# Decoder with self, cross and two local attention blocks: wide scores as four row tiles in four banks, four sets of buffers, a new order of steps

## The diff under test

The wide scores of self and cross attention become, for each stage, eight products of 32 rows and 256 columns: two for each of four row groups, into the sample's four banks, with neighbours in different row groups and banks. The keys are laid out for two heads in each row group, not four. A quad is now made of the heads of one row group, and all four quads of a stage are scored in one step. The masks of a stage are written ahead of its score products. In the local layers, scores and attend alternate between the halves of the rows and columns. Quad j keeps bank j from scores to transposes, and has its own buffers for probabilities, transposes, maxima, sums and reciprocals; the waits for the quad two before are gone. The squares and rotated halves of the local layers reuse two of these buffers each. The two loads of the self attention weights are issued from ScalarE's queue, a table is loaded there at the start, the warming matmuls are 12 in place of 5, and both samples follow a new order of steps in which each step is named for its sample.

```diff
+WARMING = 12
...
+    0; 1: self values; 0: maximum 0 0, maximum 0 1; 1: project self; 0: exponentials 0 0, maximum 0 2, maximum 0 3,
+    row sums 0 0; 1: transpose context; 0: normalise probabilities 0 0; 1: self keys, self queries, read context; 0:
+    exponentials 0 1; 1: scores 0; 0: exponentials 0 2, row sums 0 1, normalise probabilities 0 1, exponentials 0 3,
+    row sums 0 2; 1: maximum 0 0; 0: normalise probabilities 0 2, transposes 0 0; 1: maximum 0 1; 0: transposes 0 1;
...
-                ("qT", [P, KT, P]), ("wide", [P, 2, KT, QUAD * P]),
-                ("qTl", [P, IT, P]), ("kTl", [P, IT, P]),
+                ("qT", [P, KT, P]), ("kT", [P, KT, 2, P]), ("kTc", [P, KT, 2, P]),
+                ("ra", [P, 2, INNER]), ("qTl", [P, IT, P]), ("kTl", [P, IT, P]),
                 ("V", [P, 2, D]), ("Vc", [P, 2, D]), ("Vl", [P, INNER]),
-                ("oT", [P, IT, P]), ("sq", [P, 2, INNER]),
+                ("oT", [P, IT, P]),
                 ("ss", [P, 2, HEADS]), ("rn", [P, 2, HEADS])):
             m[name] = sb(f"{name}_{s}", shape)
         for name, shape in (("probs", [P, QUAD, P]), ("pT", [P, QUAD, P]),
-                            ("negmax", [P, QUAD]), ("rsum", [P, QUAD]), ("rec", [P, QUAD]), ("gate", [P, P])):
-            m[name] = [sb(f"{name}{i}_{s}", shape) for i in range(2)]
-
-        m["kT"], m["kTc"] = (m.wide[:, i].rearrange("p t (h c) -> p t h c", c=P) for i in range(2))
-        m["ra"], m["rb"] = (m.wide[:, i] for i in range(2))
+                            ("negmax", [P, QUAD]), ("rsum", [P, QUAD]), ("rec", [P, QUAD])):
+            m[name] = [sb(f"{name}{i}_{s}", shape) for i in range(QUAD)]
+        m["gate"] = [sb(f"gate{i}_{s}", [P, P]) for i in range(2)]
+        m["sq"], m["rb"] = ([t[:].rearrange("p h c -> p (h c)") for t in of[2:]] for of in (m.probs, m.pT))
+
...
+        m["banks"] = (m.S[0], m.S[1], m.T, m.O)
...
-            sp.dma_start(w_self[:, :, 0:2 * D], a["w_self"][:, :, 0:2 * D]).then_inc(ld_self, 16)
-            sp.dma_start(w_self[:, :, 2 * D:], a["w_self"][:, :, 2 * D:]).then_inc(ld_self_v, 16)
+            sp.dma_start(b_cols[:], a["b_cols"]).then_inc(ld_biases, 16)
...
-            def scores(m, phase, j):
-                (wide_scores if phase <= CROSS else local_scores)(phase, m, j, BEFORE[phase] + j)
-
-            def wide_scores(phase, m, j, i):
-
-                if j == 0:
-                    pe.wait_ge(m.s_qT_ready, (1, 1 + KT)[phase])
-                    if phase == SELF:
-                        pe.wait_ge(m.s_v_ready, 2)
-                    else:
-                        pe.wait_ge(m.s_vc_ready, 2)
-                if phase == SELF and j < KT:
-                    pe.wait_ge(m.s_kT_ready, (1, KT)[j])
-                if j >= 2:
-                    pe.wait_ge(m.s_probs_ready, i - 1)
-                add_mask(phase, m, i)
-                t, row = divmod(j * QUAD * QK_DIM, P)
-                rows, keys = slice(row, row + QUAD * QK_DIM), m.kT if phase == SELF else m.kTc
-                pe.matmul(m.S[i % 2][:], m.qT[rows, t, :], keys[rows, t].rearrange("p h c -> p (h c)"),
-                          start=phase == CROSS, stop=True).then_inc(m.s_scores, 1)
-
-            def add_mask(phase, m, i):
-
-                if phase != CROSS:
-                    pe.wait_ge(mask_set, 2)
-                    pe.matmul(m.S[i % 2][:], ident_16[:], mask_16[:].unsqueeze(1).broadcast_to([P, QUAD, P]),
+            def add_masks(m, phase):
+
+                pe.wait_ge(mask_set, 2)
+                for j in range(QUADS[phase]):
+                    pe.matmul(m.banks[j][:], ident_16[:], mask_16[:].unsqueeze(1).broadcast_to([P, QUAD, P]),
                               start=True, stop=False)
 
-            def local_scores(phase, m, j, i):
-
-                if j == 0:
-                    pe.wait_ge(m.s_qT_ready, 1 + KT + phase - CROSS)
-                    pe.wait_ge(m.s_kT_ready, KT + phase - CROSS)
-                add_mask(phase, m, i)
-                rows = slice(j * DH, (j + 1) * DH)
+            def scores(m, phase):
+                (wide_scores if phase <= CROSS else local_scores)(phase, m)
+
+            def wide_scores(phase, m):
+
+                if phase == SELF:
+                    pe.wait_ge(m.s_qT_ready, 1)
+                    pe.wait_ge(m.s_kT_ready, 1)
+                    pe.wait_ge(m.s_v_ready, 2)
+                    pe.wait_ge(m.s_cT_ready, 1)
+                    add_masks(m, phase)
+                else:
+                    pe.wait_ge(m.s_qT_ready, 1 + KT)
+                    pe.wait_ge(m.s_xT_ready, 2)
+                    pe.wait_ge(m.s_kc_ready, KT)
+                    pe.wait_ge(m.s_vc_ready, 2)
+                keys = m.kT if phase == SELF else m.kTc
+                for t in range(KT):
+                    for g in range(QUAD):
+                        rows = slice(g * GROUP, (g + 1) * GROUP)
+                        last = pe.matmul(m.banks[g][:, t * 2 * P:(t + 1) * 2 * P], m.qT[rows, t, :],
+                                         keys[rows, t].rearrange("p h c -> p (h c)"), start=phase == CROSS,
+                                         stop=phase == CROSS or t == KT - 1)
+                        if t == KT - 1:
+                            last.then_inc(m.s_scores, 1)
+
+            def local_scores(phase, m):
+
+                pe.wait_ge(m.s_qT_ready, 1 + KT + phase - CROSS)
+                pe.wait_ge(m.s_kT_ready, phase - CROSS + 1)
+                add_masks(m, phase)
                 for t in range(IT):
-                    last = pe.matmul(m.S[i % 2][:, t * P:(t + 1) * P], m.qTl[rows, t, :], m.kTl[rows, t, :],
-                                     start=False, stop=t == IT - 1)
-                last.then_inc(m.s_scores, 1)
+                    for j in range(2):
+                        rows = slice(j * DH, (j + 1) * DH)
+                        last = pe.matmul(m.S[j][:, t * P:(t + 1) * P], m.qTl[rows, t, :], m.kTl[rows, t, :],
+                                         start=False, stop=t == IT - 1)
+                        if t == IT - 1:
+                            last.then_inc(m.s_scores, 1)
 
             def transpose_probs(m, phase, j):
-                i = BEFORE[phase] + j
-                if i:
-                    pe.wait_ge(m.s_pT_ready, i)
-                pe.wait_ge(m.s_normed, i + 1)
+                pe.wait_ge(m.s_normed, BEFORE[phase] + j + 1)
                 for h in range(QUAD):
-                    last = pe.transpose(m.T[:, h * P:(h + 1) * P], m.probs[i % 2][:, h, :], ident[:])
+                    last = pe.transpose(m.banks[j][:, h * P:(h + 1) * P], m.probs[j][:, h, :], ident[:])
                 last.then_inc(m.s_pT_bank, 1)
 
-            def attend_pairs(phase, m, j, i):
-
-                if j == 0:
-                    if phase == SELF:
-                        pe.wait_ge(m.s_cT_ready, 1)
-                    else:
-                        pe.wait_ge(m.s_vc_ready, 2)
-                pe.wait_ge(m.s_pT_ready, i + 1)
+            def attend_pairs(phase, m, j):
+
+                pe.wait_ge(m.s_pT_ready, BEFORE[phase] + j + 1)
                 values = m.V if phase == SELF else m.Vc
-                t = j * QUAD // TILE_HEADS
-                for pair in range(QUAD // 2):
-                    row = (j * QUAD * QK_DIM + pair * PAIR) % P
+                rows = slice(j * GROUP, (j + 1) * GROUP)
+                for t in range(KT):
                     for e in range(2):
-                        last = pe.matmul(m.O[row:row + PAIR, t * P:(t + 1) * P], values[:, e, t * P + row:t * P + row + PAIR],
-                                         m.pT[i % 2][:, 2 * pair + e, :], start=e == 0, stop=e == 1)
+                        last = pe.matmul(m.S[0][rows, t * P:(t + 1) * P], values[:, e, t * P:(t + 1) * P][:, rows],
+                                         m.pT[j][:, 2 * t + e, :], start=e == 0, stop=e == 1)
                 last.then_inc(m.s_av_bank, 1)
 
-            def attend_local(phase, m, j, i):
-                if j == 0:
-                    pe.wait_ge(m.s_v_ready, 1 + phase)
-                pe.wait_ge(m.s_pT_ready, i + 1)
+            def attend_local(phase, m):
+                pe.wait_ge(m.s_v_ready, 1 + phase)
+                pe.wait_ge(m.s_pT_ready, BEFORE[phase] + QUADS[phase])
                 for t in range(IT):
-                    h = 2 * t + j
-                    last = pe.matmul(m.O[j * DH:(j + 1) * DH, t * P:(t + 1) * P], m.Vl[:, h * DH:(h + 1) * DH],
-                                     m.pT[i % 2][:, t, :], start=True, stop=True)
+                    for j in range(2):
+                        h = 2 * t + j
+                        last = pe.matmul(m.O[j * DH:(j + 1) * DH, t * P:(t + 1) * P], m.Vl[:, h * DH:(h + 1) * DH],
+                                         m.pT[j][:, t, :], start=True, stop=True)
                 last.then_inc(m.s_av_bank, 1)
 
-            def attend(m, phase, j):
```

(119 more changed lines are left out.)

105 lines of the change are left out of this document (82 added, 23 removed), and 7 rows, old and new, of the table TURNS.

## The computation

```python
# self attention: 16 heads of 16, causal
Q = jnp.einsum('bsd,hkd->bhsk', x, WQ)          # K and V alike
scores = jnp.einsum('bhqd,bhkd->bhqk', Q, K) / math.sqrt(d_k)
scores = jnp.where(causal, scores, -jnp.inf)
probs = jax.nn.softmax(scores, axis=-1)
attn = jnp.einsum('bhqk,bhkv->bhqv', probs, V)
...
# cross attention: 16 heads of 16, no mask, with biases
# two local layers: 8 heads of 64, causal within the one window of 128
q = l2norm(q) * qs
k = l2norm(k) * ksc
q, k = rotary_xpos(q, k)
o = local_attention(q, k, v)
x = x + o @ wo
...
h = a * jax.nn.gelu(g, approximate=False)
x = x + h @ w2 + b2
...
x = x + _L0_attn_ref(_layernorm(x, axis=-1), ...)
x = x + _L0_xattn_ref(_layernorm(x, axis=-1), ctx_1024, ctx_1024, ...)
x = x + _L0_ffn_ref(_layernorm(x, axis=-1), ...)
```

## Where the time went without the edit

| what | before |
|---|---|
| time, median of three runs | 183.94 us |
| span of the profiled execution (slowest core, core 2) | 185.8 us |
| spans of the eight cores in it | 173.9 to 185.8 us |
| TensorE (PE) busy | 161.6 us, 87% |
| VectorE (DVE) busy | 92.5 us, 50% |
| ScalarE (ACT) busy | 73.9 us, 40% |
| GpSimd (POOL) busy | 65.8 us, 35% |
| moved by DMA | 12.39 MB |

### Its profile

The page is one execution under the profiler, slowest core; times in us unless marked ns, Lnnn a source line. Parts: engine busy times, 40 slices in busy tenths (PEclk is TensorE's granted clock), DMA queues, the critical chain, the costliest instruction groups (busy, mean ns, idle before and its releaser), DMA issues.

```text
span 185.8 us, 3244 instructions; the slowest of 8 cores (173.9 to 185.8 us)
## 1 busy us (share of the span) xinstructions
PE 161.6 (87%) x878; PEld 110.0 (59%) x878; DVE 92.5 (50%) x217; ACT 73.9 (40%) x274; POOL 65.8 (35%) x95
## 2 busy tenths in 40 slices
PE   6469992999979999887997979999989879899994
PEld 5269321368655445553563757897654457778972
DVE  3504451435663586636995423634585952247430
ACT  0032680633114497003328762532421959415410
POOL 1600009443030267414887141400446492334000
PEclk9957997558996699979999999999999999999999
DMA  3888799999400000000000000000000000000001
GB/s 70 255 245 131 134 280 322 335 313 332 153 10 0 0 2 5 0 0 0 0 0 0 4 0 2 4 2 0 0 0 4 0 0 2 0 0 4 2 4 56
DMA packets 6449, 12.39 MB, mean 67 GB/s; under 512 B 1740, under 2 KB 5024, under 8 KB 5920
## 3 DMA queue, kind: packets, MB, share of 16 engines
q1 hardware_dynamic: 6432, 12.19, 22.4%
HBM read 11.92 MB, written 0.26 MB: 66 GB/s over the span
## 4 chain that ended last, share of the span: by engine, by line
PE 55%; DVE 11%; issue 8%; SPq 7%; DMA 6%; POOL 6%; ACT 4%; DVEq 1%; ACTq 0%; POOLq 0%
PE scores L476 7%; PE transposes L424 7%; PE transposes L385 7%; DMA b<-in_b 6%; PE outputs L484 6%; PE scores L307 6%; PE scores L357 5%; PE outputs L401 4%; PE scores L375 3%; PE scores L300 2%; PE transposes L476 2%; POOL probs L812 2%; PE outputs L411 2%; DVE wide L637 2%; ACT probs L742 1%
## 5 line engine op out<-in xcount | busy, mean ns | idle before, releaser
L812 POOL TENSOR_TENSOR probs<-probs,rec 128x512 f32<-128x512 f32 x24 | 25.2, 1060 | 31.7 <-DVE rec L589 31.6
L742 ACT ACTIVATE probs<-scores,negmax 128x128 f32<-128x128 f32 x64 | 22.5, 394 | 17.2 <-PE transposes L385 11.8
L571 DVE TENSOR_REDUCE negmax<-scores 128x4 f32<-128x512 f32 x24 | 16.4, 688 | 18.6 <-PE scores L357 13.1
L385 PE MATMUL transposes<-ident,probs 128*128 128x128 f32 x96 | 16.8, 308 | 5.4 <-POOL probs L812 5.0
L357 PE MATMUL scores<-wide,qT 64*128 64x512 f32 x32 | 20.1, 817 | 0.4 <-DVE qT L562 0.2
L385 PEld LDWEIGHTS transposes<-ident,probs 128*128 128x128 f32 x96 | 11.7, 156 | 14.2 <-issue 13.8
L476 PE MATMUL scores<-hT,w 128*128 128x128 f32 x128 | 16.6, 277 | 0.7 <-DVE hid L680 0.7
L307 PE MATMUL scores<-w_qkv,xL 128*128 128x512 f32 x32 | 15.9, 631 | 0.9 <-ACT xL L710 0.9
L476 PEld LDWEIGHTS scores<-hT,w 128*128 128x128 f32 x128 | 15.5, 192 | 1.6 <-issue 1.5
L598 DVE COPY pT<-transposes 128x512 f32<-128x512 f32 x16 | 10.8, 686 | 8.8 <-PE transposes L385 8.6
L742 ACT ACTIVATE probs<-scores,negmax,rn 128x128 f32<-128x128 f32 x32 | 14.2, 461 | 2.0 <-DVE negmax L581 2.0
(11 more groups left out here) (105 smaller groups left out, 271.5 us busy)
## 6 DMA issues: line engine op xcount, KB each, us to landing
w_qkv<-in_w_qkv SPq DMA_DIRECT2D x2, 1536.0 KB, 18.4
w<-in_w SPq DMA_DIRECT2D x2, 1386.0 KB, 20.8
w<-in_w SPq DMA_DIRECT2D x2, 640.0 KB
wo_loc<-in_wo_loc SPq DMA_DIRECT2D x2, 512.0 KB, 18.4
w_cross<-in_w_cross SPq DMA_DIRECT2D x1, 768.0 KB, 6.3
w_self<-in_w_self SPq DMA_DIRECT2D x1, 512.0 KB, 5.2
X<-in_x SPq DMA_DIRECT2D x2, 128.0 KB, 2.1
w_self<-in_w_self SPq DMA_DIRECT2D x1, 256.0 KB, 5.2
```

Source lines behind the costliest of these rows:

```text
L385: last = pe.transpose(m.T[:, h * P:(h + 1) * P], m.probs[i % 2][:, h, :], ident[:])
L571: dve.tensor_reduce(m.negmax[i % 2][:], m.S[i % 2][:].rearrange("p (h c) -> p h c", h=QUAD), AX.X, ALU.max, negate=True).then_inc(m.s_negm ...
L742: last = act.activation(m.probs[i % 2][:, h, :], m.S[i % 2][:, h * P:(h + 1) * P], ACT.Exp, scale=scale, bias=m.negmax[i % 2][:, h:h + 1], ...
L812: pool.tensor_tensor(m.probs[i % 2][:], m.probs[i % 2][:], m.rec[i % 2][:].unsqueeze(2).broadcast_to([P, QUAD, P]), ALU.mult).then_inc(m.s ...
```

## Timing with the edit

Change in run time: -7.4%.

The kernel after takes 171.51 us, the median of four runs (170.18 to 174.22), and the kernel before 184.32 us beside it (183.8 to 192.9). The ratio is 0.926, with a 95% interval of 0.916 to 0.936.

A forecast was written before the change was run, and what follows sets the result against it. The prediction took TensorE, busy 161.6 of 185.8 us, to bound the kernel. From 184 us it took 18 for TensorE's products and 3 for the start, and added 5 for new idle time: 168 us, range 160.5 to 177.0 us.

The forecast's parts named there:

- the start: Start of the run: rotary factors behind the first normalisation and weights from a second queue give perhaps 3 us.
- The wide scores: Self and cross attention scores: four row tiles side by side take 4.4 us, or 6 us with low clock, against 20.1 us.
- the 14 us: TensorE time that the row-tiled wide scores were to remove in self and cross attention, most of it on the path.
- The local scores and attend: Local layers: scores of 9.2 us and attend of 7.2 us halve if pairs alternating between halves overlap, 8 us less.
- Wide attend: Cross and self attention: less overlap in one group of 32 columns, 5.1 us may become 7 in cross, some 4 us more altogether.
- new idle time: TensorE: shorter products uncover waits on the other engines, giving back 5 us.
- The way to end slower: Wide scores: fp32 row tiles do not overlap and cost 17.6 us, wide attend adds 4 us, 187 us total; slower 0.04.
- The products: TensorE net about 18 us less: wide scores 14 us and local products 8 us less, wide attend 4 us more.

## Afterwards

### Why the prediction was right in its total and wrong in its shares

The prediction said 168 us (160.5 to 177), and the kernel takes 171.5 us. Point by point:

- The main cause of the gain was named and priced too low. The measured gain of 13 us has two main parts, and the larger is the place of the rotary factors on POOL. In the kernel before they stood ahead of the first softmax normalisation and waited for the last of eleven small loads, until 27.4 us on core 2; then they took 2.8 us themselves. The first normalisation, whose input was ready at 24.3 us, came at 30.2 us. With that one step moved behind the four normalisations of sample 0's self attention and nothing else changed, the kernel before takes 176.2 to 178.6 us in place of 186.6 to 189.4 us on the same chip. With it put back into the kernel after, 180.3 us in place of some 171 us: 9 us. No run separates the wait for the loads from the factors' own 2.8 us.
- The prediction gave the start only 3 us, with the reason that "much of that stretch holds TensorE work that has to be done anyway". This is the step that failed. TensorE did run out of work: it idled 3.8 us on core 2 before, and 8.9 us with the step put back into the kernel after. Then it ran at half its clock: from 32 to 40 us core 2 was granted 0.50 and finished 21 records, where core 7, whose loads landed 3.2 us earlier, was granted 1.00 and finished 93. Three more cores whose loads landed as late as core 2's took 7.5 to 8.6 us longer than core 7; core 2 took 11.9 us longer, as it had a second stretch at a low clock (0.57 from 56 to 64 us), whose cause stays open. The work in that stretch did have to be done, but at half the clock it took far longer, and the prediction had no term for that.
- The wide scores were foreseen at 4.4 to 6 us in place of 20.1 us, and take 4.6 us: fp32 products in four row tiles and four banks do run side by side. But the 14 us were put down as if nearly all came to the end. With products of all 128 rows, which take 3.62 us for one stage in place of 1.13 us, the wide scores take 14.6 us and the kernel 176.6 us: 10 us of TensorE's time are worth 6 us, and only 3 us where the rotary factors stand early (180.2 to 183.2 us). Part of the 20.1 us was also the low clock and not the form of the products: with the factors moved alone, the old wide scores take 16.4 us.
- The local scores and attend, now alternating between halves, were to save TensorE 8 us and save 9.2 - 5.6 + 7.2 - 4.4 = 6.4 us. None of it shows at the end: core 7, the fastest in both traces, needs 102.8 us from the first projection of the local layers to its last instruction before, and 104.9 us after. TensorE is busy 5.8 us less in that part and idle 7.9 us more. No run isolated the halves, nor told whether the new order, the lower clock of single stretches or waits took the gain back.
- Wide attend, the product with the values in self and cross attention, was to add 4 us, since a step now stays in one group of 32 columns, and adds 2.8 us (9.4 to 12.2 us). Eight of its records in a row take 0.64 us on core 7 before and 1.06 us after.
- Five us were put down for new idle time. The sum is 2.9 us (24.2 to 27.1 us on the slowest cores), but that hides a trade: up to the first projection of the local layers TensorE's idle time fell from 13.3 to 7.8 us, and behind it rose from 11.0 to 19.2 us. What the shorter local products freed ended as idle time.
- The twelve warming matmuls were left out of the sum. With five in the kernel after, the clock from 8 to 16 us falls from 1.00 to 0.57 and the kernel takes 172.4 to 172.9 us, beside 169.7 and 171.4 us on the same chip; the size of this term is not settled. With the 128-row products and the early factors together the kernel takes 182.5 and 184.0 us, beside 184.5 and 186.6 us of the kernel before, so all the rest of the change, its warming, second queue, new order, own buffers and alternating halves, is worth some 2 us.
- The way to end slower, that fp32 row tiles do not overlap, did not come about; and even without their overlap the kernel would have been faster, at 176.6 us, mainly because of the step moved on POOL: with that step early as well it took 182.5 and 184.0 us.

The errors had opposite signs. The start was put at 3 us and is worth about 9, 6 us too small. The products were put at 18 us less 5 us for new idle time, so at 13 us, and are worth some 6, about 7 us too large. That they nearly cancelled was luck: the total came within its range for that reason, and not because the path was understood.

### What to carry to other kernels

Look at the cores one by one before pricing a change. Where the slowest takes 12 us longer than the fastest for the same work, find the first stretch in which their clocks or counts of records differ, and what released the engine there. Do not put a wait for late loads, which are needed only later, ahead of the first short step of an engine that works in order: here it cost the wait, and, on six of the eight cores of the kernel before, 8 us of TensorE at half its clock behind it. And price overlap of matmuls at what lies on the chain: here 10 us of TensorE's time ahead of the local layers were worth 6 us, and 5.8 us less of it in the local layers gave nothing.

### What the runs showed of the hardware

A change between full-height and row-tiled products seems to cost about 0.2 us, once per group. In the chain of the kernel before, one wide score product of 64 rows and 512 columns adds 1.09 us and a local group of four 64-row products of 128 columns (eight records) adds 1.08 us, while 512 columns with all 128 rows add 0.86 us, half of the last row here, which is two products:

```profile
102.17 1.08 PE scores L375 x8
...
129.12 1.73 PE scores L307 x4
```

The 0.2 us is the same for one product and for four, so it belongs to the group. The chain of the kernel after has it once for a whole stage, in the first of these four rounds of products in four row tiles:

```profile
16.14 0.41 PE scores L380 x2
16.57 0.20 PE scores L380 x2
16.78 0.20 PE scores L380 x2
17.00 0.20 PE scores L380 x2
```

The Trainium skill (TensorEngine Tiling (Array Packing), Key Properties) states that a change of the tiling mode drains TensorE; the traces agree with such a cost, but no run isolated it. By them, the change has 8 such groups in scores where there were 24, an estimated 16 x 0.2 = 3.2 us of TensorE's time. It is part of the savings of the score products named above, not a further gain.
